# Opening joined with the first attention, router logits joined with routing, and part of the routing moved into the next stage

**Profiler page.** One profiled execution on the slowest core, in us unless ns is written; L12 is line 12 of the kernel. 1 busy time (PEld: TensorE's weight loads), 2 busy tenths in 40 slices (PEclk: granted clock), 3 DMA queues, 4 the chain that ended last, 5 costly groups with the idle time before them and its releaser, 6 DMA issues. The chain is left out here.

```text
span 1941.8 us, 42092 instructions
## 1 busy us (share of the span) xinstructions
PE 1629.4 (84%) x15122; PEld 935.5 (48%) x15122; DVE 1432.8 (74%) x2776; ACT 1092.0 (56%) x2216; POOL 422.2 (22%) x545
## 2 busy tenths in 40 slices
PE   3987469989999993667999999999997857999950
PEld 2775359966666661221222222222223647977730
DVE  5776877744444446869999999999981887756657
ACT  1444635533333333524999999999996454544422
POOL 3000236611221222220000000000000125834432
PEclk9997779999999996876999999999998968999975
DMA  6700025521111114421121121121003303444445
GB/s 248 286 1 6 1 91 168 170 63 61 59 58 60 60 37 147 121 89 50 39 62 44 40 62 41 44 60 40 19 18 110 106 1 100 143 127 124 130 135 168
DMA packets 113091, 164.47 MB, mean 85 GB/s; under 512 B 20278, under 2 KB 89788, under 8 KB 110588
## 3 DMA queue, kind: packets, MB, share of 16 engines
q1 hardware_dynamic: 97372, 117.85, 20.3%
q0 software_dynamic: 15520, 43.93, 6.0%
HBM read 89.07 MB, written 72.37 MB: 83 GB/s over the span
## 5 line engine op out<-in xcount | busy, mean ns | idle before, releaser
L1511 DVE TENSOR_REDUCE sa_row_max<-psum 128x1 f32<-128x1024 f32 x512 | 582.4, 1214 | 12.1 <-PE psum L1393 12.0
L1494 ACT ACTIVATE sa_probs<-psum 128x512 f32<-128x512 f32 x1024 | 549.8, 597 | 37.5 <-PE psum L1444 28.0
L1393 PE MATMUL psum<-v_k_max,v_q_stack 48*128 48x512 f16 x1024 | 301.3, 399 | 24.1 <-DVE sa_row_max L1511 16.2
L1424 PE MATMUL psum<-sa_probs,sa_v_now 128*32 128x256 f32 (+1 forms) x3840 | 321.2, 406 | 0.1
L1444 PE MATMUL psum<-v_q_stack,sa_k_main 49*128 49x512 f16 x1024 | 309.9, 385 | 1.7 <-ACT sa_probs L1494 1.4
L1988 PE MATMUL psum<-m0w_all,m0fx_xt_high 128*128 x568 | 192.7, 381 | 0.5 <-DVE m0fx_xt_low L1920 0.5
L1444 PEld LDWEIGHTS psum<-v_q_stack,sa_k_main 49*128 49x128 f16 x1024 | 64.8, 94 | 221.1 <-ACT sa_probs L1494 209.4
L1424 PEld LDWEIGHTS psum<-sa_probs,sa_v_now 128*32 128x32 f32 x3840 | 75.8, 108 | 190.0 <-issue 100.2
L1934 DVE TENSOR_TENSOR m0fx_ht_low<-psum,m0fx_ht_high 128x512 f16<-128x512 f32 x71 | 49.1, 692 | 134.4 <-ACT m0fx_ht_high L1902 134.4
L1317 POOL TENSOR_SCALAR sa_max_half<-sa_o_sb 128x128 f16<-128x128 f32 x32 | 9.2, 288 | 553.2 <-ACT sa_o_sb L1485 553.2
L1896 ACT ACTIVATE m0fx_gate<-psum 128x512 f32<-128x512 f32 x71 | 42.4, 597 | 152.3 <-PE psum L1988 152.3
(11 more groups left out here) (355 smaller groups left out, 3366.6 us busy)
## 6 DMA issues: line engine op xcount, KB each, us to landing
x_rows<-la_blank SPq DMA_DIRECT2D x18, 1032.0 KB, 8.8
v_q_stack<-q_scratch SPq DMA_DIRECT2D x192, 64.0 KB, 2.4
m0s_all<-x_rows SPq DMA_DIRECT2D x71, 129.0 KB, 2.0
m1fx_x_in<-x_rows SPq DMA_DIRECT2D x71, 129.0 KB, 2.1
m0fs_stage<-in_up SPq DMA_DIRECT2D x16, 512.0 KB, 4.1
m0g_got<-y_rows SPq DMA_DIRECT2D x32, 256.0 KB, 3.8
o_scratch<-sa_o_sb POOLq DMA_DIRECT2D x32, 256.0 KB, 2.5
wo_o_in<-o_scratch SPq DMA_DIRECT2D x32, 256.0 KB, 3.7
```

What stands on the lines that cost most here:

```text
L1393: nc.tensor.matmul(mx_ps[m % 2][:, half * 512:(half + 1) * 512], q_stack[h][side:side + ROWS, head, qt * P:(qt + 1) * P], k_max[side:side ...
L1424: last = nc.tensor.matmul(o_ps[32 * g:32 * g + 32, cols], v_now[:, kt, kv, :], probs[(GROUPS * step + g) % 16][:, cols], start=(kt == 0), ...
L1494: nc.scalar.activation(probs[at % 16][:, :], st_ps[bank_of(at)][:, :], ACT.Exp, scale=0.25 / (QK_SCALE * QK_SCALE)).then_inc(s["expd"], 1)
L1511: nc.vector.tensor_reduce(row_max[n % 2][:, at % QT, column:column + 1], mx_ps[m % 2][:, :], AX.X, ALU.max).then_inc(s["maxed"], 1)
```

**Old kernel.**

| | us |
|---|---|
| timed runs | 1940.11, 1947.62, 1946.88 (median 1946.88) |
| profiled execution, whole | 1943.56 |
| its span, first to last instruction | 1941.8 |
| PE busy | 1629.4 (84%) |
| DVE busy | 1432.8 (74%) |
| ACT busy | 1092.0 (56%) |
| POOL busy | 422.2 (22%) |

**Task.**

```
x = x + ln(linear_attention(ln(x)))   # q,k = elu(.)+1; out = q (k^T v) / (q . sum k)
x = x + ln(moe0(ln(x)))               # shared expert + 8 experts, top 2 by sigmoid, weights normalised
x = x + ln(softmax_attention(ln(x)))  # 16 heads, 4 key/value heads
x = x + ln(moe1(ln(x)))               # shared expert + 8 experts, top 2 of a softmax
```

**Patch.** The opening is no longer a stage. x is loaded in five pieces, of which the first two are half a sequence each. The attention's DVE list starts with the statistics of tiles 0 to 3, the low parts of the weights and the first three `norm`s, then takes the statistics of tiles 4 to 7. The statistics of sequences 1, 2 and 3 are taken in the first four slots of sequence 0, 1 and 2, two tiles a slot, with the aggregate in the fourth. POOL makes the reciprocal roots in between: two before its masks, the others ahead of chunks 2, 5 and 8 of the blank filling.

`router_logits` and `route` become one stage, `routing`. Masks are made by POOL at its start. The comparison runs in two parts, for tiles 0 to 23 ahead of the last round and for tiles 24 to 31 behind it, and the two products run in f16, in two parts too. One scan over 256 elements, which a mask restarts at each expert, takes the place of eight scans and a copy out of PSUM. Counts are rounded up by adding and subtracting a large float, without integers. The weights and the expert table are made by a new class `RoutingEnd` on DVE at the start of `shared_expert`.

```diff
-                    x_statistics(core, x_dram, a["qkv0"], qkv_high, qkv_low)
-                    filled = linear_attention(core, qkv_high, qkv_low, a["bias_q0"], a["bias_kv0"], x_rows,
+                    filled = linear_attention(core, x_dram, a["qkv0"], qkv_high, qkv_low, a["bias_q0"], a["bias_kv0"], x_rows,
...
+    PIECES = ((0, G), (G, TB)) + tuple((b * TB, (b + 1) * TB) for b in range(1, B))
+    COUNTED_IN = TB // 2
...
                 for q in range(CHUNKS):
+                    if q % 3 == 2:
+                        powers(2 + q // 3)
                     ge(pool, zeros_out[q % 2], q // 2 * 32)
...
+                    if b + 1 < B and w < COUNTED_IN:
+                        if w == 0:
+                            dve.wait_ge(x_in[b + 2], 16)
+                        for u in range(2):
+                            count((b + 1) * TB + 2 * w + u)
+                        if w == COUNTED_IN - 1:
+                            aggregate(b + 2)
...
+    EARLY = T - ROUND * G
...
+                dve.wait_ge(s["masks"], 8)
+                choose(0, 0, EARLY)
                 keep(NG // ROUND - 1)
                 maxima(NG // ROUND - 1)
                 find(NG // ROUND - 1)
+                choose(1, EARLY, T)
...
+                dve.wait_ge(s["counted"], 2)
+                then(nc.vector.tensor_tensor_scan(running[:, :, :].rearrange("p e t -> p (e t)"),
+                                                  going_on[:, :, :].rearrange("p e t -> p (e t)"),
+                                                  total_ps[:, 0:E * T], 0.0, ALU.mult, ALU.add))
...
+                ending.vector_weights(dve)
                 for i in range(3):
                     norm(i)
+                ending.vector_experts(dve)
                 slots(dve, slot)
```

More of the change, by code:

```diff
@@ L622, in _, with powers @@
                     nc.gpsimd.memset(kv_lin[j][:, :, P:P + 1], 1.0).then_inc(s["ones_set"], 1)
+                def powers(n):
+                    first, last = PIECES[n]
+                    at = slice(first, last)
+                    stats.rstd(pool, core.rstd[:, at], first, last - first, n, core.minus_half[:, at], eps_added,
+                               rstd_done)
+                for n in range(2):
+                    powers(n)
                 nc.gpsimd.memset(head_mask[:, :], 1.0).then_inc(s["masks"], 1)
@@ L743, in _ @@
                 norm(2, 0)
+                dve.wait_ge(x_in[1], 16)
+                for i in range(G, TB):
+                    count(i)
+                aggregate(1)
                 low(1, 1)
+                dve.wait_ge(s["bias_in"], 32)
+                dve.wait_ge(s["ones_set"], 2)
                 slots(slot)
@@ L2198, in router_logits @@
     AHEAD = 2
+    EARLY = T - ROUND * G
+    TO_TILES = 1.5 * 2.0 ** 23 * P
     xt = core.xt
     with Phase(nc, name) as ph:
+        top = ph.sb("top", [P, T, 8])
+        index = ph.sb("index", [P, T, 8], mybir.dt.uint32)
+        expert_iota = ph.sb("expert_iota", [P, E])
+        chosen = ph.sb("chosen", [P, 2, T, E])
+        both = ph.sb("both", [P, E, T], F16)
+        index_f = ph.sb("index_f", [P, T, 2])
+        all_ones = ph.sb("all_ones", [P, P], F16)
+        before = ph.sb("before", [P, P], F16)
+        going_on = ph.sb("going_on", [P, E, T])
+        running = ph.sb("running", [P, E, T])
+        needed = ph.sb("needed", [P, E])
+        starts = ph.sb("starts", [P, E])
+        slot = ph.sb("slot", [P, E, T])
+        picked = ph.sb("picked", [P, 2, T, E])
+        slot_f = ph.sb("slot_f", [P, 2, T])
+        shifted = ph.sb("shifted", [P, T, E])
         bias = ph.sb("bias", [P, E])
@@ L2261, in _ @@
                     multiply(g)
+                pe.wait_ge(s["masks"], 8)
+                for n, (first, last) in enumerate(((0, EARLY), (EARLY, T))):
+                    pe.wait_ge(s["both_done"], n + 1)
+                    nc.tensor.matmul(rank[:, :, first:last], before[:, :], both[:, :, first:last], start=True, stop=True)
+                    nc.tensor.matmul(total[:, :, first:last], all_ones[:, :], both[:, :, first:last], start=True,
+                                     stop=True).then_inc(s["counted"], 1)
             @block.scalar
@@ new lines, in _ @@
+                then(nc.vector.tensor_scalar(needed[:, :], running[:, :, T - 1], (P - 1) / 2, TO_TILES, ALU.add, ALU.add))
+                then(nc.vector.tensor_scalar(needed[:, :], needed[:, :], TO_TILES, None, ALU.subtract))
+                then(nc.vector.tensor_tensor_scan(r.ends[:, :], all_ones[:, 0:E], needed[:, :], 0.0, ALU.mult, ALU.add))
+                then(nc.vector.tensor_tensor(starts[:, :], r.ends[:, :], needed[:, :], ALU.subtract))
+                then(nc.vector.tensor_tensor(slot[:, :, :], rank, running[:, :, :], ALU.add))
@@ new lines, in _ @@
+                then(nc.vector.tensor_tensor(slot[:, :, :], slot[:, :, :],
+                                             starts[:, :].unsqueeze(2).to_broadcast([P, E, T]), ALU.add))
+                for c in range(2):
+                    last = nc.vector.tensor_tensor(picked[:, c, :, :], chosen[:, c, :, :],
+                                                   slot[:, :, :].rearrange("p e t -> p t e"), ALU.mult)
+                then(last)
+                then(nc.vector.tensor_reduce(slot_f[:, :, :].rearrange("p c t -> p (c t)"),
+                                             picked[:, :, :, :].rearrange("p c t e -> p (c t) e"), AX.X, ALU.add))
```

344 lines of the change are left out of this document (159 added, 185 removed).

**Estimate beforehand.** Bare time before PE's start, PE from the second attention sequence and DVE's routing chains were taken as the bounds; attention -14.6 and routing -13.0 gave -27.6, 1916.0 from the profile, 1919.3 from the median; forecast 1918, range 1908 to 1928.

**Effect.** The kernel now needs 1.2% less time.

| | us | |
|---|---|---|
| before | 1944.74 | median of four runs (1940.11 to 1947.62) |
| after | 1919.72 | median of four runs (1918.87 to 1922.58) |
| ratio | 0.9876 | 95% interval 0.9852 to 0.9901 |
| profiled execution | 1943.56, after 1920.26 | |

The changed kernel is 25 us faster by the medians, 23.3 by the two profiled executions. A second measurement on another chip gave 0.9869 (0.9854 to 0.9884). The forecast was 1918, with 1908 to 1928 as its range. It was right, and its sum was 4 us too good: I predicted -27.6 from the profiled execution, and 2.6 too good by the medians. That 1918 lies only 1.7 from 1919.72 is in part luck.

The account below looks back on a forecast made before the run.

Parts of the forecast that it names:

- The opening: Start of the kernel: first half sequence lands at 6.2, PE starts at 11.6 instead of 31.64, 20.0 earlier.
- The 0.5 that I charged for the four more statistics: First attention tiles: four more statistics and an aggregate, 2.2, mostly under DVE's wait for the first projection; charged 0.5.
- The memsets: Slots 1 and 2 of the attention: POOL's blank memsets hold DVE's norm; one hit, 1.3, between 0 and 2.8.
- The statistics: Statistics in attention slots cost 0.6, 1.5 and 1.5 in the first three sequences, 3.6 together; PE's wait near 1.8.
- Rival (2): Attention: inserted statistics cost nothing past the first sequence, as PE's queue makes up the delay; 3.0 less, 1915; chance 12%.
- the free slots: Slots 0 to 2 of the first sequence: a statistics pair, 0.68, fits in DVE's 0.86 idle and costs nothing.
- The powers: Attention: POOL's powers beside DVE's normalisations charged at nothing; upper end 1.2 each for three.
- The routing: DVE chain after the last index search: 1.9 + 0.9 + 4.1 = 6.9 instead of 14.31 in the first mixture.
- the 7.4 and 7.7 of the forecast: Gains claimed from the shorter routing chain: 7.4 in the first mixture, 7.7 in the second.
- The payback: Start of the shared expert: the weights cost 1.0 in the first mixture, 1.15 in the second; the table costs nothing.

Follow-up runs that it names:

- e5: After with one wait more: POOL waits for each of the two blank memsets to end before issuing the next; one time, 1913.47.
- e10: After with blank memsets before POOL's first power, statistics spread and aggregates cut in two, expert-major layout, table behind tiles 4 to 9, weights behind third norm; 1913.79, 0.9852.
- e12: After with blank memsets before POOL's first power, statistics spread and aggregates cut in two, expert-major layout; weights and table placed as in after; 1912.93, 0.9842 of before.
- e8: After with blank memsets ahead of POOL's first power, and the routing's chosen and picked laid out expert by expert; one time, 1912.09.
- e7: After with blank memsets ahead of POOL's first power, and the expert table's six steps put behind tiles 4 to 9 of the shared expert; one time, 1913.98.
- e1: Before with the first half of the change alone: opening joined with the attention, routing and shared expert as before; 1931.12, 0.9940 of before.

**Why the prediction was right, and where its sum was off.**

**The number.** The sum gives 1916.0 from the profiled execution and 1919.3 from the median of three runs of before, 1946.88; I said 1918. The later median of four is 1944.74, 2.1 lower, so a gain that was too large met a start that was too high. That is the luck in the 1.7 between 1918 and 1919.72.

**The opening.** First piece, power, first norm, PE at 11.53 for 11.6: right, and the sum of 20.0 with it. The 0.5 that I charged for the four more statistics was not there: the first `add_bias` is still 20.0 ahead.

**The memsets: the term that was mis-sized.** I had the mechanism and the slot. I took one hit of 1.3 and an upper end of 2.8 for two norms hit. What came was one norm held 2.57 by both memsets, and 0.7 in the next slot, where PE ran at its low level: 3.3. The step that failed is the price of a hit, 1.4 for each memset, which assumed that DVE gets in between two back-to-back instructions of POOL, and the clock was left out. e5 shows that it does only if POOL itself waits there.

**The statistics.** 0.6 in the first sequence, then 1.6 and 1.5 (fifth slots of the second and third): 3.7 for 3.6. PE's wait was 1.90 for 1.8. Rival (2), that PE's queue absorbs them, is out. That the clock falls behind about every fourth such wait was not in the sum; in the profile of after it did not. The reading of the free slots as those with 0.86 of idle DVE was too narrow, though: e10 and e12 show that pairs cost little in PE-bound slots too, 0 to 0.3, and that the lump is what costs.

**The powers.** Charged at nothing, cost nothing. Rows 7 spoke for this against the lock of the Trainium skill ("SBUF — State Buffer", section "SBUF: two separate sides"). For the powers the rows were right; for the memsets the lock was.

**The routing.** Chain 7.5 for 6.9: the comparison in two parts 2.6 for 1.9, the wait for the products of PE 0.4 for 0.9, the steps behind 4.5 for 4.1. The mis-sized terms are the sum `both` (0.62 from start to start, where a comparison of the same 192 elements took 0.33) and the products (1.09 for 0.79), both longer for the order they cross (e8). Of the 6.8 that the chain is shorter the first stage gained 6.4, and of 7.1 the second gained 6.1, not the 7.4 and 7.7 of the forecast. The `both` written across its order also held `keep` back 0.2, and in the second mixture a norm beside the memsets of POOL's masks, which now stand there, took 0.90 instead of 0.40. The rest, some 0.2 in the first stage and 0.3 in the second, I can't place.

**The payback.** 0.75 for 1.0 and 1.55 for 1.15: 2.3 for 2.15. That the weights are what is paid and the table lies under ACT's table load is shown by e7 and e10 for the first mixture. In the second, e7 makes the table 0.55 of the 1.55, and the weights stand 0.99 ahead of the first norm in the trace of after; the difference from before alone would not show it, as e1 had 7.08 there without either.

**The sum.** -12.8 (attention, counted at the first norm of the routing; 0.3 of the attention's gain is lost in the unedited `wo` stage, which took 67.2 to 68.4 in the fourteen profiles and so shows nothing), -6.4 + 0.75 and -6.1 + 1.55: -23.0 against -27.6. Of the 4.6 between them the memsets are 2.0 and the routing's chain 2.6; the other terms nearly cancel. The profiled executions differ by 23.3, since the stretches named under the table add +1.2, -3.0 and +1.6. The medians differ by 25.0.

**What to carry to other kernels.**

A POOL memset beside a tuned DVE loop is not free because it is on an idle engine. Put it where DVE idles anyway, or leave POOL a wait between two of them, or give DVE the form with two inputs, at 0.07 for each norm here. Work slipped into the slots of an engine off the bound is nearly free in small pieces: a lump of 1.6 passed straight through, pieces of 0.7 cost 0 to 0.3 each. Before moving work behind its consumer's start (weights behind the norms), look who else waits for it; here POOL's scatters did, and through a buffer they came back to PE.

**What the hardware showed that I had not expected.**

One DVE instruction was held 2.57 us by two POOL memsets of 1.8 back to back, and 0.97 with a wait between them; the form with two inputs ran at 0.47 inside one.

The same 1.90 wait of PE in the same code was followed by the lower clock level 5 times of 18, at 1.3 to 1.7 us each; what decides it no row shows. It is part of why two executions of one kernel differ: after lost it in no such slot in its first profile and in one in its second.

A tile written across its order took 0.99 us for 192 elements instead of 0.36, and delayed the next instruction too (0.42 for 0.23). Read across its order, 512 elements took 1.01 instead of 0.69.
